# A mixer whose opening stands in the block of its pairs, with softplus in factored squares

## The edit

The first block is gone: normalization, dt, decay sums and the first products stand at the head of the engines' programs of the second block, in its tiles. Softplus was a reciprocal and an odd polynomial; now it is z + e - e^2 * p(e), where e = exp(-|v|), and p is a product of four factors (square + constant): ScalarE makes the squares, VectorE multiplies them, each half of the rows by itself. GpSimd adds z + e. The decay sums are stored by halves. The turned dt and sums go out of PSUM by ScalarE, not VectorE. The dt products use banks 4 and 5. Gate's and C's products go to banks 2 and 3, x's and B's to 0 and 1, and a product waits for the reader of the one before the last.

```diff
-        with ExitStack() as inner:
...
-            block = inner.enter_context(nc.Block())
...
-                dve.wait_ge(ex, 6)
-                chained(dve.tensor_scalar(s1[:, :], e[:, :], 2.0, None, ALU.add))
-                chained(dve.reciprocal(s1[:, :], s1[:, :]))
...
-                for n in (11, 9, 7, 5, 3):
-                    chained(dve.scalar_tensor_tensor(out=pl[:, :], in0=pl[:, :], scalar=1.0 / n, in1=w2[:, :],
-                                                     op0=ALU.add, op1=ALU.mult))
...
+            # sync
+            load_w(RAW + 1, RAW + 1)
+            load_w(RAW + 2, RAW + 2)
+            store_cum(0)
+            load_w(RAW + 3, RAW + 3)
+            store_cum(1)
+            sp.wait_ge(cum_stored, 32)
...
+            # scalar
+            def dt_exponential(half):
+                cols = slice(half * 512, (half + 1) * 512)
+                act.wait_ge(dt_proj, half + 1)
+                act.activation(e[:, cols], ps[:, 4 + half, :], ACT.Abs, bias=head[:, 0:1]).then_inc(dt_abs, 1)
+                act.activation(z[:, cols], ps[:, 4 + half, :], ACT.Relu, bias=head[:, 0:1]).then_inc(dt_abs, 1)
+                act.wait_ge(dt_abs, 2 * half + 2)
+                act.activation(e[:, cols], e[:, cols], ACT.Exp, scale=-1.0).then_inc(dt_exp, 1)
+                act.wait_ge(dt_exp, half + 1)
+                act.activation(e2[:, cols], e[:, cols], ACT.Square).then_inc(dt_factor, 1)
+
+            def dt_factors(half):
+                cols = slice(half * 512, (half + 1) * 512)
+                for n, (scale, _, _) in enumerate(SOFTPLUS):
+                    used = 4 * half + n
+                    if used >= 2:
+                        act.wait_ge(dt_step, CUM_READY * ((used - 2) // 4) + (used - 2) % 4 + 1)
+                    act.activation(factor[:, (n % 2) * 512:(n % 2 + 1) * 512], e[:, cols], ACT.Square, scale=scale,
+                                   bias=shifts[:, n:n + 1]).then_inc(dt_factor, 1)
...
+            mln.normalize_act(act, 0)
+            act.wait_ge(dt_in, 16)
+            act.copy(dt_hi, dt_raw).then_inc(dt_split, 1)
+            for t in range(NT):
+                if t + 1 < NT:
+                    mln.normalize_act(act, t + 1)
+                if t == 7:
+                    dt_exponential(0)
+                mln.hi_act(act, t)
+                if t == 2:
+                    act.wait_ge(c_in, 5 * 16)
+                    act.activation(head[:, 2:3], head[:, 1:2], ACT.Exp).then_inc(rate_done, 1)
+            act.wait_ge(shifts_made, 4)
+            dt_factors(0)
+            dt_exponential(1)
+            dt_factors(1)
...
+            # vector
+            def dt_and_sums(half):
+                cols = slice(half * 512, (half + 1) * 512)
...
+                for n, (_, _, rest) in enumerate(SOFTPLUS):
+                    dve.wait_ge(dt_factor, done + n + 2)
+                    if n:
+                        dve.wait_ge(dt_step, base + n)
+                    dve.scalar_tensor_tensor(out=poly[:, cols], in0=factor[:, (n % 2) * 512:(n % 2 + 1) * 512],
+                                             scalar=rest, in1=poly[:, cols] if n else e2[:, cols],
+                                             op0=ALU.add, op1=ALU.mult).then_inc(dt_step, 1)
...
+            for half in range(2):
+                dt_and_sums(half)
             for n, dst in ((1, bT), (2, cT), (3, xT[:, 0, :])):
                 for half in range(2):
                     conv_taps(n - 1, dst, lead_w[:, (n - 1) * MK:n * MK], half, 2 if n == 2 else 0)
...
+            # tensor
-                    three_pass(pe, ps[:, half, :], lambda k: (w_hi[:, at % 2, k, :], w_lo[:, at % 2, k, :]),
+                    three_pass(pe, ps[:, 2 * ((at + 1) % 2) + half, :],
+                               lambda k: (w_hi[:, at % 2, k, :], w_lo[:, at % 2, k, :]),
...
-            product(3, 3)
-            product(4, 4)
+            for t in range(5):
+                mln.turn_pe(pe, t)
+            dt_product(0)
+            mln.turn_pe(pe, 5)
+            mln.turn_pe(pe, 6)
+            product(1, 1, ("conv", 0), (0,))
+            mln.turn_pe(pe, 7)
+            dt_product(1)
+            product(1, 1, ("conv", 0), (1,))
+            product(2, 2, ("conv", 1))
+            product(3, 3, ("conv", 2))
+            for n in range(4):
+                turn_dt(n)
+            product(4, 4, ("gate", 0))
+            pe.wait_ge(dt_out, 4)
             turn_x(0, 2, 0)
             over_groups(pe, body)
```

More of the change, by code:

```diff
@@ L78, with build_layernorm @@
     pass
-def build_layernorm(nc, sh, ctx, tag, bank0, n=NT, into=None, banks=2):
+def build_layernorm(nc, sh, ctx, tag, bank0, n=NT, into=None, banks=2, xn=None):
     ln = Shared()
@@ L89, in build_layernorm @@
     ln.mv = ctx.enter_context(nc.sbuf_tensor(tag + "_mv", [P, NT, 2], F32))
-    ln.xn = ctx.enter_context(nc.sbuf_tensor(tag + "_xn", [P, 2, C], F32))
+    ln.xn = xn
+    if xn is None:
+        ln.xn = ctx.enter_context(nc.sbuf_tensor(tag + "_xn", [P, 2, C], F32))
     ln.hi, ln.lo = into or [ctx.enter_context(nc.sbuf_tensor(tag + name, [P, KT, n * P], F32R))
@@ L1055 @@
 AUX_FIRST = [use for use in AUX if use[0] != "var" and (use[0] != "out" or use[1] > 1)]
+SOFTPLUS = ((0.5087390542030334, 0.44998228549957275, 0.29751530289649963),
+            (0.4228949546813965, -0.9652982354164124, 0.06819929927587509),
+            (0.46979019045829773, -0.6826319694519043, 0.5340136289596558),
+            (0.5707834959030151, -0.10904345661401749, 0.9881095290184021))
 def stream_order():
@@ L1093, in build_mixer @@
         w_hi_done, w_lo_done = sem("w_hi_done"), sem("w_lo_done")
[L1095 to L1105, removed]
@@ L1108, in build_mixer @@
-        with ExitStack() as inner:
[L1109 to L1121, removed]
-            block = inner.enter_context(nc.Block())
[L1124 to L1190, removed]
-                dve.wait_ge(ex, 6)
-                chained(dve.tensor_scalar(s1[:, :], e[:, :], 2.0, None, ALU.add))
-                chained(dve.reciprocal(s1[:, :], s1[:, :]))
-                chained(dve.tensor_tensor(s1[:, :], s1[:, :], e[:, :], ALU.mult))
-                chained(dve.tensor_tensor(w2[:, :], s1[:, :], s1[:, :], ALU.mult))
-                chained(dve.tensor_scalar(pl[:, :], w2[:, :], 1.0 / 13.0, None, ALU.mult))
-                for n in (11, 9, 7, 5, 3):
-                    chained(dve.scalar_tensor_tensor(out=pl[:, :], in0=pl[:, :], scalar=1.0 / n, in1=w2[:, :],
-                                                     op0=ALU.add, op1=ALU.mult))
[L1201 to L1222, removed]
-                for half in range(2):
-                    pe.wait_ge(ln.s["lo"], 4 * half + 4)
-                    cols = slice(half * 512, (half + 1) * 512)
-                    three_pass(pe, ps[:, half, :], lambda k: (wd_hi[:, k, :], wd_lo[:, k, :]),
-                               lambda k: (xnT_hi[:, k, cols], xnT_lo[:, k, cols])).then_inc(proj, 1)
-                pe.wait_ge(ex, 5)
-                for n in (1, 2):
-                    pe.wait_ge(w_lo_done, n)
-                    for half in range(2):
-                        cols = slice(half * 512, (half + 1) * 512)
-                        three_pass(pe, ps[:, 2 * n - 2 + half, :],
-                                   lambda k: (w_hi[:, n % 2, k, :], w_lo[:, n % 2, k, :]),
-                                   lambda k: (xnT_hi[:, k, cols], xnT_lo[:, k, cols])).then_inc(projected, 1)
-                for n in range(4):
-                    pe.wait_ge(step, STEPS)
-                    src = (dt, cum)[n // 2]
-                    for j in range(4):
-                        t = 4 * (n % 2) + j
-                        last = pe.transpose(ps[:, 4 + n, j * P:(j + 1) * P], src[:, t * P:(t + 1) * P],
-                                            sh.ident[:, :])
-                    last.then_inc(turned, 1)
@@ L1277, in build_mixer @@
         rstd_done = sem("rstd_done")
+        flat = lambda ap, letters: ap.rearrange(f"p {letters} -> p ({letters})")
+        wide = lambda ap, letters, n: flat(ap, letters)[:, n * ROWS:(n + 1) * ROWS]
+        mln = build_layernorm(nc, sh, ctx, "mln", 6, into=(xnT_hi, xnT_lo),
+                              xn=square[:, :].rearrange("p (s c) -> p s c", c=C))
+        dt_raw = x_dt[:, 0:KT, :]
+        dt_hi = g_hi[:, 0, 0:KT * P].rearrange("p (k c) -> p k c", c=P)
+        dt_lo = g_lo[:, 0, 0:KT * P].rearrange("p (k c) -> p k c", c=P)
+        head, shifts = sb("head", [MH, 3]), sb("shifts", [MH, 4])
+        z, e, poly, dt = (wide(u[:, :, :], "t c", n) for n in range(4))
+        e2, factor, da = (wide(decay[:, :, :, :], "a b c", n) for n in range(3))
+        cum, ones = squares, wide(spread[:, :, :, :], "a b c", 0)
+        dt_in, c_in, dt_split = sem("dt_in"), sem("c_in"), sem("dt_split")
+        shifts_made, rate_done, dt_proj = sem("shifts_made"), sem("rate_done"), sem("dt_proj")
+        dt_abs, dt_exp, dt_factor, dt_sum = sem("dt_abs"), sem("dt_exp"), sem("dt_factor"), sem("dt_sum")
```

(140 more changed lines are left out.)

## The program it belongs to

```python
proj = x_norm @ in_proj_w.T                     # gate, xBC, dt
xBC  = silu(causal_conv(xBC, 4 taps) + conv_b)  # x, B (8 groups), C (8 groups)
dt   = softplus(dt + dt_bias)                   # 128 heads x 1024 rows
cum  = cumsum(dt * -exp(A_log))                 # decay sums
y    = ((C B^T) * exp(cum_i - cum_j) * dt_j, j <= i) @ x + D * x
g    = y * silu(gate);  g = g * rsqrt(mean(g*g per group) + eps) * norm_w
out  = g @ out_w.T
```

## The kernel as it stood

| | us |
|---|---|
| median of 3 runs | 1969.73 (1967.98 to 1970.0) |
| the profiled execution's time | 1970.22 |
| its span | 1968.5 |
| TensorE busy in the span | 1830.1 (93%) |
| GpSimd busy | 1423.2 (72%) |
| VectorE busy | 1360.0 (69%) |
| ScalarE busy | 1167.7 (59%) |

### Its profile

How to read it: one execution, slowest core, us unless ns; L and a number is a source line. 1 busy time by engine, 2 the same in 40 slices (tenths; PEclk the granted TensorE clock), 3 DMA queues, 4 the chain that set the end, 5 groups by cost and what they waited for, 6 DMA issues and landing times. The chain is left out here.

```text
span 1968.5 us, 32300 instructions
## 1 busy us (share of the span) xinstructions
PE 1830.1 (93%) x10772; PEld 1454.5 (74%) x10772; DVE 1360.0 (69%) x1722; ACT 1167.7 (59%) x2105; POOL 1423.2 (72%) x1424
## 2 busy tenths in 40 slices
PE   6998996759999999999999999999999999999967
PEld 5765774547887888778877877787888778877845
DVE  5654565676767777686768767866777686768756
ACT  3212333327776677676667757675776676677723
POOL 4312333518996999699869978996999699869854
PEclk9997998779999999999999999999999999999988
DMA  3000001012322222222222322222222132222201
GB/s 108 2 1 23 1 1 33 28 64 85 103 76 86 76 92 97 66 91 81 87 76 78 107 63 82 96 82 81 76 91 99 64 97 76 86 76 91 76 24 52
DMA packets 107229, 136.46 MB, mean 69 GB/s; under 512 B 9024, under 2 KB 74688, under 8 KB 107072
## 3 DMA queue, kind: packets, MB, share of 16 engines
q1 hardware_dynamic: 106112, 134.28, 20.9%
q10 hardware_dynamic: 960, 0.05, 0.0%
HBM read 131.67 MB, written 2.62 MB: 68 GB/s over the span
## 5 line engine op out<-in xcount | busy, mean ns | idle before, releaser
L142 PE MATMUL ps<-mix_xnT_hi,mix_w_hi 128*128 128x512 f32 x1152 | 463.1, 402 | 11.9 <-DVE mix_xT L1617 6.2
L144 PE MATMUL ps<-mix_xnT_hi,mix_w_lo 128*128 128x512 f32 x1152 | 455.1, 395 | 0.0
L143 PE MATMUL ps<-mix_xnT_lo,mix_w_hi 128*128 128x512 f32 x1152 | 455.0, 395 | 0.0
L1617 DVE SCALAR_TENSOR_TENSOR mix_xT<-ps,mix_cur,mix_xT 128x510 f32<-128x510 f32 x378 | 279.8, 745 | 139.0 <-ACT mix_xT L1484 130.1
L1435 POOL TENSOR_SCALAR_AFFINE_SELECT mix_spread<-mix_spread 128x256 f32<-128x256 f32 x512 | 305.2, 630 | 0.0
L1637 DVE TENSOR_TENSOR mix_decay<-mix_decay,mix_cb 128x1536 f32<-128x1536 f32 x128 | 292.0, 2319 | 4.5 <-ACT mix_decay L1510 4.5
L1533 ACT ACTIVATE mix_g_hi<-mix_gated 128x512 fp32r<-128x512 f32 x128 | 81.1, 633 | 315.4 <-POOL mix_gated L1412 283.4
L142 PEld LDWEIGHTS ps<-mix_xnT_hi,mix_w_hi 128*128 128x128 f32 x1152 | 217.4, 189 | 67.9 <-issue 12.3
L1508 ACT ACTIVATE mix_decay<-mix_spread,mix_cur_ncum 128x256 f32<-128x256 f32 x512 | 254.3, 497 | 1.0 <-issue 0.6
L144 PEld LDWEIGHTS ps<-mix_xnT_hi,mix_w_lo 128*128 128x128 f32 x1152 | 217.3, 189 | 50.9
L1387 POOL TENSOR_TENSOR mix_w_hi<-mix_w_raw,mix_ones 128x512 fp32r<-128x512 f32 x141 | 146.6, 1040 | 146.4 <-PE ps L144 143.0
(11 more groups left out here) (257 smaller groups left out, 3421.2 us busy)
## 6 DMA issues: line engine op xcount, KB each, us to landing
mix_spread<-cum_rows SPq DMA_DIRECT2D x128, 512.0 KB, 4.1
mix_w_raw<-in_w_in_stream SPq DMA_DIRECT2D x144, 256.0 KB, 4.2
mix_wo_raw<-in_w_out_T SPq DMA_DIRECT2D x64, 256.0 KB, 3.4
att_w_raw<-in_w_attn_T SPq DMA_DIRECT2D x12, 256.0 KB, 4.2
x<-in_x SPq DMA_DIRECT2D x8, 256.0 KB, 4.5
ffn_w_raw<-in_w_ffn_T SPq DMA_DIRECT2D x2, 1024.0 KB, 6.1
out_rows<-x SPq DMA_DIRECT2D x8, 256.0 KB, 2.0
att_wp_raw<-in_w_proj_T SPq DMA_DIRECT2D x4, 256.0 KB, 2.9
```

What stands on the lines that cost most here:

```text
L142: pe.matmul(out, lh, rh, start=(k == 0), stop=False)
L143: pe.matmul(out, lh, rl, start=False, stop=False)
L144: last = pe.matmul(out, ll, rh, start=False, stop=(k == tiles - 1))
L1617: dve.scalar_tensor_tensor(out=d[:, :, shift:T], in0=src[:, :, 0:T - shift], scalar=w[:, MK - 1 - shift:MK - shift], in1=d[:, :, shift:T], ...
```

## Timing with the edit

The kernel now needs 1.2% less time.

The changed kernel takes 1942.49 us (median of 4 runs, 1941.53 to 1951.1) against 1969.8 us. The ratio is 0.9876 with a 95% interval from 0.9857 to 0.9894, that is 24 us less (21 to 28). Two repeats gave 0.9867 (0.9840 to 0.9894) and 0.9883 (0.9865 to 0.9901). The direction was forecast; the gain was forecast at 19 us, and the median lies 2.5 us under the range's lower end.

The account below looks back on a forecast made before the run. VectorE bounds the opening: 396 + 10.6 + three convolutions of 4.53 + 3 makes 423 us, gate's product ending 19 us earlier; banks' 1 us gain and ScalarE's 1 us loss leave 19: 1951 us, 8 in 10 within 1945 to 1958.

Parts of the forecast that it names:

- The opening: Stretch before the first group: the gate's product ends near 424 to 425 us instead of 443.7, 19 us earlier.
- VectorE's chain: Opening, 408.2 to 428.9 us: TensorE works 3.67 of 20.70 us, waiting first for VectorE's softplus steps.
- the first step: Opening: VectorE's softplus steps start near 396 us, as the first half's product now stands before the last rows.
- both halves: Opening, VectorE: five steps of about 0.65 us, decay product and two scans, 5.3 us a half, 10.6 for both.
- hand-overs between ScalarE and VectorE: Opening: some 3 us added to the steps and three convolutions, moving their end from 420 to 423 us.
- The gate's product beside the last convolution: End of the opening: 24 matmuls, 5.6 us of work, run beside the last convolution and end near 424 to 425 us.
- The banks: From the second group on: TensorE has no gaps, so the spare banks are worth about 1 us there.
- the wait whose row names the convolution: Groups, 480 us to the end: TensorE waits only 1.9 us for convolutions.
- The half clock: Opening: TensorE keeps half clock over the 96 matmuls of four products, 22.5 us more, 1973 us; slower given 0.03.

## Review

### Why the prediction was right on the side and short on the size

**The cause.** The change saves 24 us of 1969.8 (ratio 0.9876, 0.9857 to 0.9894). Two parts of equal size carry it. The factored squares in place of the reciprocal and the polynomial, put alone into the old kernel, shortened the mixer from 1596.1 to 1586.0 us, all of it in the opening (from the mixer's start to the first group of heads). The spare banks for gate's and C's products, put alone into the old kernel, gave the same 1586.0 us, 7.6 of the 10.1 us between the first group's and the last group's start. For joining the two blocks and working by halves some 3 us of the 23.4 that the traces show are left, by subtraction; no run shows them alone, and traces of one kernel differ by up to 2.4 us.

**The opening: right mechanism, too large a gain.** The forecast named VectorE's chain as what TensorE waits for and put the first step 23.6 us after the mixer's start; it came at 23.7. From there it gave both halves 10.6 us, 5.3 each. The first half took 5.64 us (391.63 to 397.27), near the reckoning; the second took 9.5, from 398.16 to 407.63. In it GpSimd splits weights and adds, and steps of 0.76 us took 1.37, the decay product 1.37 for 0.49. With two of the weight tiles' splits held back until these steps were done, the steps fell to 0.76 and 0.49 us, and the opening from 59.2 to 55.4. So the mis-sized term is GpSimd in VectorE's way, 3.8 us (the steps' excess, 0.43 + 1.81 + 0.72 + 0.88), which the old order didn't have: there GpSimd stood still through most of the chain. Of the 3 us set aside for hand-overs between ScalarE and VectorE 1.1 were needed (0.88 and 0.20), so the last convolution ended 2.7 us late (53.3 us after the mixer's start for 50.6) and not 4.5.

The Trainium skill, SBUF — State Buffer, section "SBUF: two separate sides", says that VectorE and GpSimd share one pair of SBUF ports as an exclusive lock for a whole instruction, for VectorE's operations with two SBUF inputs among others, and that the loser waits. The traces agree in what was slowed (steps on SBUF alone, and GpSimd's split, 1.48 us for 1.04) and in what wasn't (the convolution out of PSUM, 4.50 us either way).

**The gate's product beside the last convolution: it came later.** The forecast had it end 52 us after the mixer's start; it ended at 57.4 (425.40 less 367.97). Ahead of it stands x's product, which shares its banks with B's and waited 6.8 us for B's convolution, and then ran 11 matmuls at half clock, some 0.2 us more for each. The forecast has no term for this wait. With x's first product in the banks of the dt product the opening fell from 59.2 to 56.0 us. The opening gave 13.6 us where 19 were forecast. With both obstacles eased in one kernel (x's product in those banks, one weight tile's split held back) it took 54.5 us, close to the 53.9 that 19 us less would be.

**The banks: 1 us forecast in the groups, 8 to 9 measured.** This was the step that failed most. From the first group's start to the last's it was 1279.2 us and is 1270.5. The forecast added up the wait whose row names the convolution, 1.9 us, and called TensorE gapless otherwise. Over five passes of the loop over the groups the old trace has three rows of waits: 8.8 us for the copies of the C-B products, which the change leaves, 1.4 for x's convolution, and 3.9 named "issue", 0.6 to 0.9 at the start of each pass. The forecast passed over the last, though the list of waits that gave it the 1.9 us has that row too. The gap is no fixed cost of the loop's turn: with C's products in the spare banks it is gone (also without gate's), with C's back it is there again (4.1 us). Gate's products do the same for the 1.3 to 1.4 us. Together these waits are 5.3 of the 7.3 us that five passes lost; the other 2.0 us show as less busy time of the same matmuls (905.53 us, then 903.49). Most of that is the same ten waits: a row counts as idle only what lies behind the 0.40 us of the last matmul's record, though matmuls in a run start 0.23 us apart. So from 693.85 to 694.51 the row has 0.26 us of waiting and TensorE lost 0.43, and from 800.05 to 801.12 it has 0.68 and lost 0.84; ten times 0.16 to 0.17 is some 1.6 us. Why the gap behind C's product carries the name "issue" was not shown.

**The half clock.** The way to a slower kernel was half clock over all 96 matmuls of the four opening products, 22.5 us. The traces show it for those behind a wait only: 11 of x's product behind the 6.8 us, about 2 us in all. Weight products that followed others ran at full clock.

**The two errors cancelled.** 5 us too much in the opening and 7 to 8 too little in the groups made a forecast near the result for half-wrong reasons. That it came within 8.5 us of the measured time is luck.

### What to carry to other kernels

A gap that a profile calls "issue" at a loop's turn may be a wait that it can't name; before calling a steady stage full, compare the length of a pass with the sum of its work, since a microsecond there counts once for every pass. When work moves under a chain on VectorE, look what GpSimd does beside it: steps on SBUF alone took 1.6 to 2.8 times as long here, while reads out of PSUM were spared. And edits that each shorten a stage needn't add up: x's first product in other banks and GpSimd's splits held back took 3.8 and 3.7 us off the mixer by themselves, and together (with one split held back) 3.4. TensorE, ready sooner, waited 1.9 us elsewhere and ran at half clock soon after. That is one trace; the changed kernel lost 2 us to such a stretch in one of its own three, without an edit.

### What the runs showed of the hardware

A one-input step of VectorE was slowed more than the two-input ones: the decay product took 1.37 us beside GpSimd's split and 0.49 alone, the steps with two inputs 1.37 and 0.76.

The granted clock fell after short waits too, not always. In the kernel with x's first product in other banks and one split held back it was 1.00 over 6 us with 4.07 of them busy, up to a wait of 1.9 us, and 0.72 on average over the 6 us behind it, while the changed kernel, which kept TensorE busy over the same part, had 1.00 there. The same wait had either outcome: with only C's products in the spare banks TensorE waited 1.8 us for the C-B copies in each of five passes, and behind one of the five the clock was 0.75 over 6 us, behind the others 1.00. That pass took 184.94 us, the others 183.17 on average. A difference of 1 to 2 us between two single traces should be held against the granted clock of their stretches before an edit is given the credit.
